# Second attention's norm and the gate's norm folded into weights and a bias step, integer row numbers, and a new order of all steps

## What was changed

The second attention's norm no longer runs on VectorE: the residual itself is transposed, the weight is scaled by the gain and its column means are taken off once at the start (p_gain, p_scale, p_fold0 to p_fold3, p_folds, p_bias), and the bias step d_b multiplies by the reciprocal deviation. The gate is treated alike, while the normed row is still written for the experts. Row numbers are held as integers, and two copies are gone. The down bias is split into three parts on 128 partitions and sent to its rows by DMA (p_parts, p_rows). Registers with the expert's number are loaded a step earlier. Every rank of ORDER is new; its list of fillers has 227 entries in place of 335, and 47 in place of 131 at ranks from 500 on. A line that is only "..." marks what is left out.

```diff
     "w_fill": (1, 2, 3, 4, 5, 6, 7, 8, 9, 10, 11, 12, 13, 14, 15, 16, 17, 18, 19, 20, 21, 22, 25, 26, 27, 28, 29, 30,
...
-        369, 389, 390, 391, 392, 393, 394, 444, 445, 451, 452, 465, 501, 502, 503, 504, 505, 506, 523, 566, 567, 568,
-        569, 572, 573, 587, 588, 589, 593, 594, 598, 599, 639, 640, 659, 668, 671, 672, 746, 747, 844, 851, 869, 870,
-        871, 899, 900, 901, 902, 903, 970, 971, 983, 984, 985, 1012, 1013, 1173, 1174, 1175, 1176, 1177, 1178, 1179,
-        1182, 1189, 1190, 1191, 1293, 1294, 1295, 1296, 1297, 1298, 1299, 1330, 1331, 1332, 1333, 1334, 1335, 1336,
-        1401, 1404, 1405, 1406, 1407, 1441, 1442, 1443, 1444, 1463, 1464, 1465, 1466, 1467, 1468, 1469, 1470, 1509,
-        1514, 1515, 1533, 1534, 1535, 1536, 1537, 1560, 1561, 1701, 1702, 1727, 1728, 1823, 1824, 2124, 2129, 2130,
-        2168, 2169, 2174, 2175, 2176, 2177, 2317, 2318, 2496, 2497, 2498, 2499, 2510, 2538, 2539, 2549, 2553, 2554,
-        2555, 2556, 2557, 2558, 2767, 2768, 2769),
...
+        377, 378, 379, 401, 402, 414, 469, 470, 471, 472, 500, 501, 502, 503, 548, 549, 557, 558, 559, 815, 816, 938,
+        939, 951, 952, 953, 954, 955, 1069, 1070, 1197, 1198, 1199, 1200, 1235, 1236, 1237, 1238, 1239, 1240, 1370,
+        1371, 1372, 1373, 1386, 1387, 1388, 1885, 2084, 2085, 2395, 2396, 2397, 2398, 2654, 2655, 2656),
...
+        b_cols = sb("b_cols", [P, E * D // P])
+        b_three = sb("b_three", [P, 3, E * D // P], BF16)
...
-            (b_down[:], b2.rearrange("(a e) h -> a (e h)", a=1).broadcast_to([P, E * D])),
+            (b_cols[:], b2.rearrange("e h -> (e h)").rearrange("(p j) -> p j", p=P)),
...
-                wait(sp, z_v, s - 8, "idx")
+                if s >= 8:
+                    wait_turn(sp, y_out[s % 4], s - 8, 4, 16)
...
+            def p_rows(n):
+                sp.wait_ge(s_p.sem, s_p.upto(0, "parts"))
+                sp.wait_ge(parts_v.sem, parts_v.upto(0, "low"))
+                for j in range(3):
+                    sp.dma_start(b_parts[32 * j:32 * j + 1, :], b_three[:, j, :]).then_inc(parts_in, 16)
...
             def d_xT(n):
-                pe.wait_ge(c_v.sem, c_v.upto(n, "xh"))
+                pe.wait_ge(c_v.sem, c_v.upto(n, "res"))
                 claim("d_xT", n)
                 for t in range(T):
-                    mm = nc.tensor.transpose(bank("d_xT", n)[:, t * P:(t + 1) * P], xh2[:, t, :], eye)
+                    mm = nc.tensor.transpose(bank("d_xT", n)[:, t * P:(t + 1) * P], r1[:, n % 2, t, :], eye)
                 mm.then_inc(d_t.sem, 1)
 
             def d_qkv(n, t):
                 pe.wait_ge(d_s.sem, d_s.upto(n, "xT"))
+                if n == 0:
+                    pe.wait_ge(fold_v.sem, fold_v.upto(0, "w2"))
...
             def f_hT(n):
-                pe.wait_ge(f_v.sem, f_v.upto(n, "xh"))
-                for t in range(T):
-                    mm = nc.tensor.transpose(out2[:, t * P:(t + 1) * P], row[:, n % 2, t, 0:D], eye)
+                pe.wait_ge(f_v.sem, f_v.upto(n, "x2"))
+                for t in range(T):
+                    mm = nc.tensor.transpose(out2[:, t * P:(t + 1) * P], r2[:, n % 2, t, :], eye)
                 mm.then_inc(f_t.sem, 1)
 
             def f_gate(n):
                 pe.wait_ge(f_s.sem, f_s.upto(n, "hT"))
+                if n == 0:
+                    pe.wait_ge(fold_v.sem, fold_v.upto(0, "w2"))
...
+            def p_fold(n, j):
+                pe.wait_ge(consts_in, 16 * len(CONSTS))
+                pe.wait_ge(gain_s.sem, gain_s.upto(0, ("b2", "w2")[j]))
+                claim(f"p_fold{j}", n)
+                left = (t_y[:, 0, :], t_y[:, 1, :]) if j == 0 else (ones, ones)
+                nc.tensor.matmul(bank(f"p_fold{j}", n)[:, 0:3 * D], left[0], w_qkv2[:], start=True, stop=True)
+                nc.tensor.matmul(bank(f"p_fold{j}", n)[:, 3 * D:3 * D + E], left[1], w_gate[:], start=True, stop=True
+                                 ).then_inc(fold_t.sem, 1)
...
+            def p_fold2(n):
+                pe.wait_ge(fold_v.sem, fold_v.upto(0, "b2"))
+                claim("p_fold2", n)
+                nc.tensor.transpose(bank("p_fold2", n)[:, 0:D], b_qkv2[:, 2 * D:3 * D], eye).then_inc(fold_t.sem, 1)
+
+            def p_fold3(n):
+                pe.wait_ge(gain_s.sem, gain_s.upto(0, "bv"))
+                claim("p_fold3", n)
+                nc.tensor.matmul(bank("p_fold3", n)[:, 0:D], t_y[:, 2, :], w_out2[:], start=True, stop=True
+                                 ).then_inc(fold_t.sem, 1)
...
+                expert_of[s] = pe.value_load(slots[0:1, 0, s:s + 1], min_val=0, max_val=E - 1)
 
             def g_down(s):
                 if s == 0:
-                    pe.wait_ge(parts_v.sem, parts_v.upto(0, "pick"))
-                e = pe.value_load(slots[0:1, 0, s:s + 1], min_val=0, max_val=E - 1)
+                    pe.wait_ge(s_p.sem, s_p.upto(0, "pick"))
+                    pe.wait_ge(parts_in, 16 * 3)
+                e = expert_of.pop(s)
...
             def d_xTc(n):
-                if n == 0:
-                    act.wait_ge(weights_in, WEIGHTS_IN)
-                    nc.scalar.activation(gain2[:], ln_cols[:, 0:1], ACT.Identity, scale=(1.0 + EPS) ** -0.5
-                                         ).then_inc(gain_s.sem, 1)
-                    act.wait_ge(gain_s.sem, gain_s.upto(0, "gain"))
                 act.wait_ge(d_t.sem, d_t.upto(n, "xT"))
-                nc.scalar.activation(hnT[:], bank("d_xT", n)[:, 0:S], ACT.Identity, scale=gain2[:],
-                                     bias=ln_cols[:, 1:2]).then_inc(d_s.sem, 1)
+                nc.scalar.copy(hnT[:], bank("d_xT", n)[:, 0:S]).then_inc(d_s.sem, 1)
+
+            def p_gain(n):
+                act.wait_ge(weights_in, WEIGHTS_IN)
+                act.wait_ge(consts_in, 16 * len(CONSTS))
+                nc.scalar.activation(gain2[:], ln_cols[:, 0:1], ACT.Identity, scale=(1.0 + EPS) ** -0.5
+                                     ).then_inc(gain_s.sem, 1)
+                nc.scalar.activation(t_y[:, 0, :], ones, ACT.Identity, scale=ln_cols[:, 1:2]).then_inc(gain_s.sem, 1)
+                nc.scalar.activation(t_y[:, 1, :], ones, ACT.Identity, scale=ln_cols[:, 3:4]).then_inc(gain_s.sem, 1)
+
+            def p_scale(n):
+                act.wait_ge(gain_s.sem, gain_s.upto(0, "gain"))
+                act.wait_ge(fold_t.sem, fold_t.upto(0, "x0"))
+                nc.scalar.activation(w_qkv2[:], w_qkv2[:], ACT.Identity, scale=gain2[:]).then_inc(gain_s.sem, 1)
+                nc.scalar.activation(w_gate[:], w_gate[:], ACT.Identity, scale=ln_cols[:, 2:3]).then_inc(gain_s.sem, 1)
+
+            def p_turn(n):
+                act.wait_ge(fold_t.sem, fold_t.upto(0, "x2"))
+                nc.scalar.copy(t_y[:, 2, :], bank("p_fold2", n)[:, 0:D]).then_inc(gain_s.sem, 1)
...
             def f_hTc(n):
                 act.wait_ge(f_t.sem, f_t.upto(n, "hT"))
-                nc.scalar.activation(h2T[:], out2[:, 0:S], ACT.Identity, scale=ln_cols[:, 2:3],
-                                     bias=ln_cols[:, 3:4]).then_inc(f_s.sem, 1)
+                nc.scalar.copy(h2T[:], out2[:, 0:S]).then_inc(f_s.sem, 1)
...
+                wait(dve, d_t, n - 2, "xT")
...
-            def c_xh(n):
-                dve.wait_ge(c_p.sem, c_p.upto(n, "rstd"))
-                wait(dve, d_t, n - 1, "xT")
-                norm(lambda t: xh2[:, t, :], r1[:, n % 2], mv1[:, n % 2], rl1[:, n % 2, 1]).then_inc(c_v.sem, 1)
+            def p_folds(n, j):
+                dve.wait_ge(fold_t.sem, fold_t.upto(0, f"x{j}"))
+                got = bank(f"p_fold{j}", n)
+                if j == 0:
+                    nc.vector.tensor_tensor(b_qkv2[:], got[:, 0:3 * D], b_qkv2[:], ALU.add).then_inc(fold_v.sem, 1)
+                    nc.vector.tensor_tensor(
+                        b_gate[:], got[:, 3 * D:3 * D + E].rearrange("p (a e) -> p a e", a=1).broadcast_to([P, T, E]),
+                        b_gate[:], ALU.add).then_inc(fold_v.sem, 1)
+                else:
+                    nc.vector.scalar_tensor_tensor(w_qkv2[:], got[:, 0:3 * D], -1.0 / D, w_qkv2[:], ALU.mult, ALU.add
+                                                   ).then_inc(fold_v.sem, 1)
+                    nc.vector.scalar_tensor_tensor(w_gate[:], got[:, 3 * D:3 * D + E], -1.0 / D, w_gate[:], ALU.mult, ALU.add
+                                                   ).then_inc(fold_v.sem, 1)
+
+            def p_bias(n):
+                dve.wait_ge(fold_t.sem, fold_t.upto(0, "x3"))
+                nc.vector.tensor_tensor(b_out2[:], bank("p_fold3", n)[:, 0:D], b_out2[:], ALU.add).then_inc(fold_v.sem, 1)
 
             def d_b(n, t):
                 dve.wait_ge(d_t.sem, d_t.upto(n, f"qkv{t}"))
                 if t == 0:
                     wait(dve, f_t, n - 2, "pv3")
                     wait(dve, d_v, n - 1, "lo")
-                nc.vector.tensor_tensor(
+                    dve.wait_ge(c_p.sem, c_p.upto(n, "rstd"))
+                    if n == 0:
```

(171 more changed lines are left out.)

173 lines of the change are left out of this document (59 added, 114 removed), and 141 rows, old and new, of the table ORDER.

## The computation

```python
def _L0_ffn_ref(x, ln1_g, ln1_b, ln2_g, ln2_b, wq, bq, wk, bk, wv, bv, wo, bo, gate_w, gate_b, w1, b1, w2, b2):
    ...
    b, s, h = x.shape
    hn = _layernorm(x, ln1_g, ln1_b)
    q = (hn @ wq + bq).reshape(b, s, NH, D).transpose(0, 2, 1, 3)
    k = (hn @ wk + bk).reshape(b, s, NH, D).transpose(0, 2, 1, 3)
    v = (hn @ wv + bv).reshape(b, s, NH, D).transpose(0, 2, 1, 3)
    scores = jnp.einsum('bqhd,bkhd->bhqk', q, k) / jnp.sqrt(jnp.float32(D))
    attn = jax.nn.softmax(scores, axis=-1)
    o = jnp.einsum('bhqk,bhkd->bhqd', attn, v)
    o = o.transpose(0, 2, 1, 3).reshape(b, s, h)
    x = x + (o @ wo + bo)
    hn2 = _layernorm(x, ln2_g, ln2_b).reshape(-1, h)
    logits = hn2 @ gate_w + gate_b
    idx = jnp.argmax(logits, axis=-1)
    mid = jax.nn.relu(jnp.einsum('th,ehf->etf', hn2, w1) + b1[:, None, :])
    y = jnp.einsum('etf,efh->eth', mid, w2) + b2[:, None, :]
    moe = y[idx, jnp.arange(hn2.shape[0])]
    return x + moe.reshape(b, s, h)
x = L0_attn_x
x = _layernorm(x + _L0_attn_ref(x, ...), axis=-1)
x = _layernorm(x + _L0_ffn_ref(x, ...), axis=-1)
```

## Where the time went without the edit

| what | value |
|---|---|
| median of 3 runs | 614.32 us (611.45 to 615.07) |
| profiled execution, its own time | 607.82 us |
| its span | 605.6 us |
| TensorE matmul busy (PE) | 525.5 us, 87% |
| VectorE busy (DVE) | 465.6 us, 77% |
| ScalarE busy (ACT) | 426.7 us, 70% |
| GpSimd busy (POOL) | 426.5 us, 70% |
| mean granted TensorE clock | 0.966 |

### Its profile

How to read it: one execution, slowest core, us unless ns; L and a number is a source line. 1 busy time by engine, 2 the same in 40 slices (tenths; PEclk the granted TensorE clock), 3 DMA queues, 4 the chain that set the end, 5 groups by cost and what they waited for, 6 DMA issues and landing times.

```text
span 605.6 us, 15799 instructions
## 1 busy us (share of the span) xinstructions
PE 525.5 (87%) x5518; PEld 318.9 (53%) x5518; DVE 465.6 (77%) x1281; ACT 426.7 (70%) x662; POOL 426.5 (70%) x473
## 2 busy tenths in 40 slices
PE   3869879999998999999889999989899987787892
PEld 2736544545444444545445656555545554467782
DVE  0654887888989989998888889899888876465452
ACT  1277737878897887989678899787877663545661
POOL 3178877688787879797887889988837282345764
PEclk9967999999999999999979999999999999899997
DMA  5602000000000000000016200000152057245560
GB/s 137 187 1 72 12 1 11 2 19 2 21 2 10 21 29 19 11 29 2 21 37 176 55 3 28 10 2 25 42 148 71 28 184 244 64 141 148 163 182 11
DMA packets 31532, 35.88 MB, mean 59 GB/s; under 512 B 6698, under 2 KB 23504, under 8 KB 31456
## 3 DMA queue, kind: packets, MB, share of 16 engines
q1 hardware_dynamic: 27520, 27.16, 15.9%
q0 software_dynamic: 2784, 6.43, 3.0%
q10 hardware_dynamic: 1152, 1.30, 0.7%
HBM read 21.97 MB, written 13.23 MB: 58 GB/s over the span
## 4 chain that ended last, share of the span: by engine, by line
PE 50%; DVE 15%; ACT 11%; issue 10%; SPq 5%; POOL 4%; DMA 4%; another core or an unknown queue 0%; ACTq 0%; POOLq 0%; DVEq 0%
PE out L896 8%; DVE mx L1255 5%; ACT p L1032 5%; PE out L781 4%; PE ring_s L862 4%; PE ring_p L962 4%; PE ring_s L882 3%; PE ring_p L720 3%; ACT p L998 3%; PE ring_s L768 3%; PE ring_p L833 2%; PE out L805 2%; PE ring_p L950 2%; PE out L786 2%; DMA qs<-mT 2%
## 5 line engine op out<-in xcount | busy, mean ns | idle before, releaser
L1255 DVE TENSOR_REDUCE mx<-ring_s 128x4 f32<-128x1024 f32 x128 | 152.7, 1217 | 15.7 <-PE ring_s L862 14.1
L1032 ACT ACTIVATE p<-ring_s 128x1024 f32<-128x1024 f32 x128 | 126.6, 1033 | 18.8 <-PE ring_s L882 15.5
L998 ACT ACTIVATE p<-ring_s 128x1024 f32<-128x1024 f32 x96 | 97.9, 1026 | 27.9 <-PE ring_s L768 27.0
L1002 ACT ACTIVATE p<-p 128x1024 f32<-128x1024 f32 x96 | 99.8, 1060 | 0.3
L1462 POOL TENSOR_SCALAR_AFFINE_SELECT p<-p 128x512 f32<-128x512 f32 (+1 forms) x96 | 75.8, 802 | 33.6 <-ACT p L1002 33.3
L1466 POOL TENSOR_SCALAR stack<-stack 128x256 f16<-128x256 f16 (+1 forms) x96 | 67.4, 723 | 42.0 <-DVE stack L1157 20.9
L1454 POOL TENSOR_TENSOR rs<-ss,small 128x40 f32<-128x40 f32 x14 | 95.0, 6784 | 1.7 <-DVE ss L1120 1.6
L896 PE MATMUL out<-p,v 128*32 128x256 f32 x1024 | 71.0, 395 | 4.4 <-ACT p L1032 3.2
L720 PE MATMUL ring_p<-blank 128*128 128x256 f16 x303 | 46.8, 294 | 10.1 <-DMA w_qkv<-in_L_attn_w_v 9.4
L862 PE MATMUL ring_s<-kc,qs 32*128 32x256 f16 x512 | 48.3, 272 | 7.5 <-DVE mx L1255 3.6
L882 PE MATMUL ring_s<-qs,kc 32*128 32x256 f16 x512 | 47.3, 277 | 7.5 <-ACT p L1032 4.0
(11 more groups left out here) (169 smaller groups left out, 1057.8 us busy)
## 6 DMA issues: line engine op xcount, KB each, us to landing
w_up<-in_L_ffn_w SPq DMA_DIRECT2D x39, 256.0 KB
routed_rows<-padrow SPq DMA_DIRECT2D x8, 660.0 KB
t_row<-routed_rows SPq DMA_DIRECT2D x39, 132.0 KB, 2.3
xs<-in_L_attn_x SPq DMA_DIRECT2D x16, 128.0 KB, 2.2
routed_rows<-padrow SPq DMA_DIRECT2D x7, 132.0 KB, 2.0
out<-t_y,t_idx POOLq DMA_INDIRECT x39
b_down<-in_L_ffn_b SPq DMA_DIRECT2D x1, 512.0 KB, 6.0
routed_rows<-row,pos POOLq DMA_INDIRECT x32
```

The costliest lines, as they stand in the source:

```text
L998: nc.scalar.activation(p1[:, u], bank(f"b_sc{u}", n)[:], ACT.Tanh, scale=float(ISQ / CAP)).then_inc(b_s.sem, 1)
L1002: nc.scalar.activation(p1[:, u], p1[:, u], ACT.Exp, scale=CAP).then_inc(b_x.sem, 1)
L1032: nc.scalar.activation(p2[:, u], bank(f"e_sc{u}", n)[:], ACT.Exp, scale=float(ISQ)).then_inc(e_s.sem, 1)
L1255: nc.vector.tensor_reduce(mx2[:, t, 2 * pair:2 * pair + 2, 2 * k:2 * k + 2], bank(f"d_mx{j}", n)[:].rearrange("p (z g s) -> p z g s", z=2, ...
```

## Timing with the edit

Change in run time: -4.6%.

The changed kernel takes 582.23 us as a median of 10 runs (578.04 to 589.5), beside 609.99 us of the kernel before in the same sessions (605.61 to 615.07). The ratio is 0.9538, with a 95% interval of 0.949 to 0.9585. By the medians that is 27.8 us less. The forecast was 14 us less, with 585 us as the lower end.

A forecast was written before the change was run, and what follows sets the result against it. TensorE and VectorE were taken to share the batch stage's limit, VectorE setting the gain: some 13 us there, plus 2 us from expert-stage copies, less about 1 us for folding, made 14 us less, 600 us; range 585 to 613 us.

The forecast's parts named there:

- VectorE sets what comes out: Batch stage: VectorE loses 17.1 us, worth 18.7 us of stage; TensorE has 24.7 us to give; some 13 us expected.
- the routed row's norm: Gate: the norm of the routed row stays, but TensorE no longer waits for it; no size given.
- 84 fewer late fillers: TensorE: fillers at ranks from 500 on fall from 131 to 47, worth 24.7 us at 294 ns each.
- the sum: VectorE in the batch stage: 17.1 us less work in all, at a density of 0.915 worth 18.7 us of stage.
- the folding steps: Start of the kernel: four TensorE steps that fold the weights once, costing about 1 us.
- the way to the other side: Ahead of the first second attention: folding chain lengthens 30 to 60 us by some 10 us, new order returns nothing: 624 us.
- The direction: Whole kernel: faster, by 14 us; chance 0.75 of faster by over 1%.
- work taken from both engines: Batch stage, about 60 to 500 us: TensorE and VectorE share the limit, so only work taken from both shortens it.
- The two-instruction forms of the gate: VectorE, gate: these forms give back a little of the work saved; no separate size given.

## Afterwards

### Why the prediction was wrong

**The cause of the 28 us is the new code together with an order made for it; neither alone gained anything.** The new code in the old order gave a ratio of 1.000, the old code in the new order 1.140, both together 0.954. What the two do together is seen at the transposes behind a residual. Second attention's norm and the gate's norm no longer stand in between, and the new order uses this: TensorE starts the transpose 3.6 us behind the residual on average instead of 7.2, and the gate's 1.1 us instead of 4.3. With the new code in the old order these distances stayed at 7.0 and 4.2 us. With the old code in the new order TensorE waited 49.7 us for the two norms at exactly these transposes.

Early transposes alone do not carry the gain. With the norm ahead of second attention put back on VectorE in the changed kernel, read by nobody, the transposes still started 3.8 us behind their residuals, but the kernel took 609.2 us: 22.9 of the 27.8 us were gone (some 18 us by its three fastest runs). VectorE has to be free of the norm too.

**"VectorE sets what comes out" was the step that failed.** The forecast took 17.1 us off VectorE in the batch stage (the norm, 13.9 us, and an integer copy, 3.2 us), turned them into 18.7 us of time, since VectorE was busy 91.5% of that stage, and let some 13 us of it through. But with the new code in the old order VectorE was busy 15.6 us less and the time did not move at all. In the other direction, VectorE's norm put back beside the new kernel cost 22.9 us for 15.2 us of work, and only 7.1 us (10.2 us of work) once it no longer waited for GpSimd's power, the step that gives the reciprocal deviation. So 15.8 us of the price go with the wait. The forecast had no term for waits: it said that TensorE no longer waits for the routed row's norm and gave that no price, and it named the new order only for its fillers and as a danger. In the kernel before, VectorE stood only 1.2 us for GpSimd ahead of the norm; there the long chain showed as late transposes, 7.2 us behind the residual. Two engines at 92% in the same stretches had been read as the limit.

The instruction that waited was also slower in itself, 517 ns on average against 363 ns for the same form without the wait. In the run with the wait, 12 of its 32 cases started just behind GpSimd's mask of the probabilities; these lasted 582 to 1130 ns and ended 0.08 us after the mask, where 17 of the other 20 lasted 315 to 349 ns. Without the wait only two started so. The Trainium skill, SBUF — State Buffer, "Who interferes with whom", says that VectorE's tensor_scalar can take the port pair which it shares with GpSimd, and that whichever comes second then stands still. The trace agrees with that in these 12 cases, though no run here takes the mask away to test it.

**The fillers were priced too high and in the wrong way.** The forecast gave 84 fewer late fillers 24.7 us at 294 ns each, took that as more than VectorE's share, and so let the fillers add nothing to the sum. But 294 ns is how long one lasts; neighbours overlap, and the group of 303 full fillers before was busy 46.8 us, 154 ns each, as the same line of the profile shows. Cut from the kernel before, the 84 took 15.2 us of busy time away. Put back into the new kernel, each behind the step that it had followed, they cost 14.9 us, about half of the gain. Taking them out paid only in the new kernel. Cut alone from the kernel before, they made it 1.5% slower, as TensorE then stood idle 11.8 us more, and its granted clock went from 0.98 to 0.89 between 60 and 150 us and from 0.97 to 0.91 between 250 and 350 us; the other matmuls took 10.0 us longer (491.8 us against 481.8). Cut from the new code in the old order they gained nothing (ratio 0.999).

These prices overlap and do not add up: 14.9 us for the fillers, 7.1 us for the norm's work and 15.8 us for its wait make more than 28 us, as each was measured alone in an order fitted to the whole.

**The start was given the wrong sign.** The forecast charged 1 us for the folding steps and named a start longer by 10 us as the way to the other side. In the traces the first batch ends 8.0 us earlier (second residual at 105.1 us, before at 113.1), and with the new code in the old order 7.4 us earlier, so the code does this by itself. It does not carry the gain by itself either: in the old order the last batch's second residual came only 1.7 us earlier (532.5 us against 534.2). Two pieces are seen in the trace. In the first batch it takes 2.9 us from the first residual to the bias step instead of 6.5. And the split of the down bias no longer stands in VectorE's line ahead of the second batch's copy of the queries (qs). VectorE's timeline before:

```profile
31.69 0.11 DVE L1387 MEMSET pick_parts<- 128x64 uint32 x1
...
32.39 1.29 DVE L1390 TENSOR_TENSOR b_down<-b_down,b_parts 128x1024 f32<-128x1024 f32 x1
33.71 1.56 DVE L1393 CAST b_parts<-b_down 32x1024 bf16<-32x1024 f32 x2
...
38.02 0.69 DVE L1163 COPY qs<-ring_p 128x1024 f16<-128x1024 f16 x1
```

It filled 31.7 to 38.0 us; the same copy starts at 35.95 us after the change. That these 2 us reach the end of the first batch is not shown. The forecast named this step in no term.

**What held.** The direction held, though not for the reason given. The premise that work taken from both engines shortens the time did not: with the new code and 84 fewer fillers, but the real steps in their old ranks, the ratio was 0.999. In the new order VectorE's work does count at about the forecast's rate: 10.2 us of it cost 7.1 us, where the forecast let 13 of 17.1 us through; but the intervals of that run and the changed kernel just touch. The two-instruction forms of the gate did give a little back, as said: VectorE's logits step went from 2.7 to 5.6 us, but the two steps behind it fell from 8.6 us to 6.6 as one, so 0.9 us net. The bias steps gave back 3.8 us, which the sum left out. The range began at 585 us and the time was 582.2; some of that miss is the base, as the forecast set out from 614.3 us and the kernel before took 610.0 us in the sessions of the comparison.

**What stays open.** Whether the old code would gain from an order made anew for it: it was tried only in the order made for the new code, with its norms moved by hand, so what is shown is that this order needs the new code. Which of the new ranks carry the gain, as the order was tried as a whole, and what the code's other pieces (the gate's norm, the integer row numbers, the down bias) give in the new order, where only second attention's norm was put back. And how the gain spreads over the batches in a run near the median, since the profiled one lay 8.3 us over it.

### What to carry to other kernels

When engines with fixed instruction orders are all near 90%, look at what each line waits for and not only at the busy time that a change removes. Here freed time stayed unused until the order was made anew, and the order made for the short chain cost 14% with the long one. Test the two halves apart before believing either. A filler matmul that keeps the clock up was worth its time here while the gaps around it stayed open, and cost its time once they were gone: remove the wait first, then the filler.
